# Adding the attention mask in VectorE's maximum instead of in a TensorE matmul

## What was changed

The scores are negated by turning the sign of q's scale at the start, and the masks are kept in f32 with their sign turned too. The mask matmuls and the bf16 identity go. For each of the four groups of a window, one VectorE instruction adds the mask to the scores, writes the sum to the probabilities' buffer in SBUF, and finds its minimum, which is the negated maximum. ScalarE's exponential then works in place in SBUF, with scale -1. TensorE may write the next scores into a bank once VectorE has read it, rather than once the exponentials are done; VectorE in turn waits for the probabilities' buffer to be free.

```diff
@@ -115,9 +115,8 @@
         x1 = sb("x1", [128, NT, H])
 
 
-        ident_bf = sb("ident_bf", [128, 128], bf16)
         masks_in = sb("masks_in", [128, 3, 2 * WIN])
-        masks = sb("masks", [128, 3, 2 * WIN], bf16)
+        masks = sb("masks", [128, 3, 2 * WIN])
         tabs = sb("tabs", [128, 2, 2, 2, DH])
         scales = sb("scales", [128, LAYERS, 2, DH])
         cos_t = sb("cos_t", [128, LAYERS, 2, 2, DH])
...
@@ -365,6 +364,8 @@
                 po.memset(xa3[i][0:1, 0, H:], 0.0)
             po.memset(hh[:, :, :], 1.0).then_inc(s["f_zeroed"], 1)
             po.wait_ge(s["f_loaded"], FL)
+            po.tensor_scalar(scales[:, :, 0, :], scales[:, :, 0, :], -1.0, None, MUL).then_inc(s["q_negated"], 1)
+            po.wait_ge(s["q_negated"], 1)
             q = DH // 2
             for l in range(LAYERS):
                 for k in range(2):
...
@@ -738,12 +739,7 @@
                 pe.wait_ge(s["kt_out"], 2 * n + pair + 1)
                 if n or pair:
 
-                    pe.wait_ge(s["exp_done"], 4 * n + 2 * pair)
-                for b in range(2):
-                    n_keys = keys(2 * pair + b).stop
-                    pe.matmul(heads4(b)[:, :, 0:n_keys], ident_bf[:, :],
-                              masks[:, min(2 * pair + b, 1), 0:n_keys].unsqueeze(1).to_broadcast([128, 4, n_keys]),
-                              start=True, stop=False)
+                    pe.wait_ge(s["max_ready"], 4 * n + 2 * pair)
                 for h in range(4):
                     for b in range(2):
                         w = 2 * pair + b
...
@@ -753,7 +749,7 @@
                             rows = slice(DH * e, DH * e + DH)
                             to = WIN * place(w, e)
                             ins = pe.matmul(heads4(b)[to:to + WIN, h, 0:n_keys], qt[sl][rows, h, WIN * w:WIN * w + WIN],
-                                            kt[sl][rows, h, key:key + n_keys], start=False, stop=(h == 3))
+                                            kt[sl][rows, h, key:key + n_keys], start=True, stop=True)
                         if h == 3:
                             ins.then_inc(s["score_ready"], 1)
 
...
@@ -918,8 +914,7 @@
             ac.wait_ge(s["bias_out"], 1)
             for l in range(LAYERS):
                 ac.activation(w1[:, l, :], w1[:, l, :], ACT.Copy, scale=ln_gb[:, 0, l:l + 1])
-            ac.copy(masks[:, :, :], masks_in[:, :, :])
-            ac.copy(ident_bf[:, :], ident[:, :]).then_inc(s["w1_scaled"], 1)
+            ac.activation(masks[:, :, :], masks_in[:, :, :], ACT.Copy, scale=-1.0).then_inc(s["w1_scaled"], 1)
 
             def rms_squares(i):
 
...
@@ -1008,11 +1003,9 @@
 
             def exps(n, w):
                 ac.wait_ge(s["max_ready"], 4 * n + w + 1)
-                if n or w >= 2:
-
-                    ac.wait_ge(s["p_turned"], 4 * n + w - 1)
                 for h in range(4):
-                    ins = ac.activation(pm[w % 2][:, h, keys(w)], heads4(w % 2)[:, h, keys(w)], ACT.Exp, bias=nmx[w % 2][:, h:h + 1],
+                    p = pm[w % 2][:, h, keys(w)]
+                    ins = ac.activation(p, p, ACT.Exp, bias=nmx[w % 2][:, h:h + 1], scale=-1.0,
                                         accum_out=rs[w % 2][:, h:h + 1])
                 ins.then_inc(s["exp_done"], 1)
 
...
@@ -1377,7 +1370,15 @@
 
             def maxima(n, w):
                 ve.wait_ge(s["score_ready"], 4 * n + w + 1)
-                ve.tensor_reduce(nmx[w % 2][:, :], heads4(w % 2)[:, :, keys(w)], AX.X, MAX, negate=True).then_inc(s["max_ready"], 1)
+                if n or w >= 2:
+
+                    ve.wait_ge(s["p_turned"], 4 * n + w - 1)
+                    ve.wait_ge(s["exp_done"], 4 * n + w - 1)
+                for h in range(4):
+                    ins = ve.tensor_tensor_reduce(pm[w % 2][:, h, keys(w)], heads4(w % 2)[:, h, keys(w)],
+                                                  masks[:, min(w, 1), keys(w)], 1.0, 3e38, ADD, MIN,
+                                                  nmx[w % 2][:, h:h + 1])
+                ins.then_inc(s["max_ready"], 1)
 
             def inv_sums(n, w):
                 ve.wait_ge(s["exp_done"], 4 * n + w + 1)
```

More of the change, by code:

```diff
@@ L38, in build @@
 def build(nc, t, out):
-    f32, bf16 = mybir.dt.float32, mybir.dt.bfloat16
+    f32 = mybir.dt.float32
     ALU, ACT, AX = mybir.AluOpType, mybir.ActivationFunctionType, mybir.AxisListType
@@ L221, in build @@
           x_staged gates_turned gates_added gw_scaled osq_ready mix_step on_ready mean_ready csq_ready
-          x1_ready f_loaded tabs_ready w1_ready w1_scaled bias_out f_zeroed xf_turned fm_ready
+          x1_ready f_loaded q_negated tabs_ready w1_ready w1_scaled bias_out f_zeroed xf_turned fm_ready
           proj sq_out v_out ss_step rn_ready ss_ready sum_ready c_ready s_ready rot_ready qk_turned qt_out
@@ L1512, in step @@
                     gated(o, 0)
+            ve.wait_ge(s["w1_scaled"], 1)
             ve.wait_ge(s["tabs_ready"], 1)
```

## What the kernel has to compute

```python
q = l2norm(q) * qs
k = l2norm(k) * ksc
q, k = rotary_xpos(q, k)
# ... within local_attention; bq is q * 8 in windows of 64, bk and bv hold the window before and the window itself
sim = jnp.einsum('bhwid,bhwjd->bhwij', bq, bk)
mask = (i < j) | (i > j + WINDOW) | (j == -1)
sim = jnp.where(mask, -jnp.finfo(sim.dtype).max, sim)
attn = jax.nn.softmax(sim, axis=-1)
out = jnp.einsum('bhwij,bhwjd->bhwid', attn, bv)
```

## Where the time went without the edit

| | |
|---|---|
| time, median of 3 runs | 515.66 us (514.51 to 516.73) |
| the profiled execution's own time | 516.47 us |
| its span in the profile | 514.7 us |
| TensorE matmuls (PE), busy | 432.1 us (84%) |
| TensorE weight loads (PEld), busy | 296.7 us (58%) |
| VectorE (DVE), busy | 366.4 us (71%) |
| ScalarE (ACT), busy | 365.5 us (71%) |
| GpSimd (POOL), busy | 298.9 us (58%) |
| mean granted TensorE clock | 0.898 |

### One profiled run, no edit

One profiled execution on the slowest core, in us unless ns is written; L12 is line 12 of the kernel. 1 busy time (PEld: TensorE's weight loads), 2 busy tenths in 40 slices (PEclk: granted clock), 3 DMA queues, 4 the chain that ended last, 5 costly groups with the idle time before them and its releaser, 6 DMA issues.

```text
span 514.7 us, 12637 instructions
## 1 busy us (share of the span) xinstructions
PE 432.1 (84%) x4568; PEld 296.7 (58%) x4568; DVE 366.4 (71%) x884; ACT 365.5 (71%) x1092; POOL 298.9 (58%) x248
## 2 busy tenths in 40 slices
PE   3996878246889999999999998999899998987843
PEld 1554554113466666767666676766667675765622
DVE  1785665776867778787877878787787878795332
ACT  1951223635878898989889898988889898887500
POOL 2355444327657676675767666586868677684210
PEclk9855577867999999999999999999999999999865
DMA  8600000000000000000000000000000000000000
GB/s 275 254 0 3 3 3 3 1 0 1 1 6 5 6 4 3 6 3 7 5 4 5 4 4 5 6 4 5 14 4 15 4 15 4 18 14 5 14 13 11
DMA packets 10255, 9.69 MB, mean 19 GB/s; under 512 B 5456, under 2 KB 8400, under 8 KB 10064
## 3 DMA queue, kind: packets, MB, share of 16 engines
q1 hardware_dynamic: 10192, 8.88, 5.3%
HBM read 6.78 MB, written 1.05 MB: 15 GB/s over the span
## 4 chain that ended last, share of the span: by engine, by line
PE 28%; DVE 21%; ACT 18%; issue 14%; DMA 12%; POOL 4%; SPq 2%; DVEq 0%; ACTq 0%; POOLq 0%; PEldq 0%
DMA xa<-xa 10%; ACT pm L1015 6%; PE bank L811 5%; DVE ss L1365 4%; DVE nmx L1380 4%; PE bank L719 3%; ACT pt L1023 3%; PE bank L790 2%; DVE h_var L1405 2%; ACT gl L1056 2%; SPq L336 2%; PE bank L780 2%; PE bank L542 1%; DVE ss L1368 1%; PE bank L731 1%
## 5 line engine op out<-in xcount | busy, mean ns | idle before, releaser
L435 POOL TENSOR_TENSOR rn<-ss,minus_half 128x16 f32<-128x16 f32 x32 | 92.9, 2903 | 21.7 <-DVE ss L1368 21.6
L719 PE MATMUL bank<-wqkv,fm 128*128 128x512 f32 x192 | 101.8, 627 | 3.6 <-DVE rot L1344 2.3
L428 POOL TENSOR_TENSOR rot<-rot,rot_s 128x1024 f32<-128x1024 f32 x32 | 75.5, 2359 | 43.3 <-DVE rot_s L1357 43.3
L1015 ACT ACTIVATE pm<-bank,nmx 128x128 f32<-128x128 f32 (+1 forms) x256 | 87.4, 364 | 8.0 <-DVE nmx L1380 8.0
L444 POOL TENSOR_TENSOR pm<-pm,rr 128x256 f32<-128x256 f32 (+1 forms) x64 | 59.7, 933 | 48.2 <-DVE rr L1384 48.2
L811 PE MATMUL bank<-h_n,w 128*128 128x256 f32 (+1 forms) x192 | 56.0, 417 | 5.4 <-DVE hh L1422 4.4
L780 PE MATMUL bank<-pt,vt 128*64 128x64 f32 (+1 forms) x1024 | 43.8, 226 | 17.9 <-ACT pt L1023 17.9
L780 PEld LDWEIGHTS bank<-pt,vt 128*64 128x64 f32 (+1 forms) x1024 | 35.5, 136 | 38.4 <-issue 27.0
L1015 ACT ACTIVATION_READ_ACCUMULATOR pm<-bank,nmx 128x1 f32 x256 | 55.6, 217 | 0.0
L1357 DVE TENSOR_TENSOR rot_s<-bank,sin_t 128x256 f32<-128x256 f32 x128 | 47.7, 413 | 8.7 <-ACT qk_sq L995 8.7
L1422 DVE SCALAR_TENSOR_TENSOR hh<-bank,b,gl 128x256 f32<-128x256 f32 (+1 forms) x48 | 23.1, 481 | 41.2 <-ACT gl L1056 41.2
(11 more groups left out here) (204 smaller groups left out, 859.2 us busy)
## 6 DMA issues: line engine op xcount, KB each, us to landing
wqkv<-in_wqkv SPq DMA_DIRECT2D x1, 1536.0 KB, 8.2
x_fm<-in_x_fm SPq DMA_DIRECT2D x4, 256.0 KB, 5.3
out_x<-x_tok SPq DMA_DIRECT2D x8, 128.0 KB, 1.8
xa<-xa SPq DMA_DIRECT2D x32, 31.8 KB
w<-in_w SPq DMA_DIRECT2D x1, 682.0 KB, 5.0
wo_sb<-in_wo SPq DMA_DIRECT2D x1, 512.0 KB, 8.8
w<-in_w SPq DMA_DIRECT2D x1, 384.0 KB, 9.9
tabs<-in_c_tabs SPq DMA_DIRECT2D x1, 256.0 KB, 4.9
```

What stands on the lines that cost most here:

```text
L428: po.tensor_tensor(rot[tile][:, :, :, :], rot[tile][:, :, :, :], rot_s[tile][:, :, :, :], ADD).then_inc(s["sum_ready"], 1)
L435: po.tensor_tensor(rn[tile][:, :], ss[tile][:, :], minus_half[:, :], POW).then_inc(s["rn_ready"], 1)
L719: pe.matmul(bank[4 + k % 2][:, :], fm[sl][:, 128 * tile:128 * tile + 128], wqkv[:, l, INNER * kind:INNER * kind + INNER], start=True, stop ...
L1015: ins = ac.activation(pm[w % 2][:, h, keys(w)], heads4(w % 2)[:, h, keys(w)], ACT.Exp, bias=nmx[w % 2][:, h:h + 1], accum_out=rs[w % 2][:, ...
```

## A guess before measuring

It took a loop of waits through VectorE, a DMA, VectorE, ScalarE and TensorE to bind. +1.4 to +2.1 us per pass, a third absorbed, became +1.2 us, times 16 about +19 us: 535 us, range 512 to 552.

## Measured

Change in run time: +4.3%.

The changed kernel takes 537.52 us (median of 4 runs, 536.32 to 539.24) against 515.09 us for the kernel before in the same comparison. The ratio is 1.0429, with a 95% interval of 1.04 to 1.0457: 22.4 us slower. The profiled execution's span is 537.4 us, its mean granted TensorE clock 0.888 (0.898 before).

What follows compares the result with a forecast made beforehand.

Steps and rivals of the forecast that it cites:

- TensorE's masks: Pipelined loop: removing four mask matmuls frees about 1 us of TensorE per pass, 16 us in all, mostly lengthening a wait.
- strongest way to the other side: Pipelined loop: TensorE's order binds, VectorE's idle time swallows longer maxima; about 500 us; chance of faster by over 0.5% 0.14.
- VectorE's longer maxima: Reductions on the chain become four instructions each: +0.8 to +1.4 us for the first two, +0.5 for the later window.
- The exponential from SBUF: ScalarE on the chain: four exponentials reading SBUF cost at most 0.5 us more per pass, probably 0.15.
- Other idle time should absorb a third: Chain per pass: other idle time takes up a third of the added +1.4 to +2.1 us, leaving +1.2 us.
- the forecast of +1.2 us per step: Whole chain in each of 16 passes: net added time after idle time absorbs a third, about +19 us in all.
- the one that the prediction named: Attention and feed-forward loop: waits through VectorE, a DMA, VectorE, ScalarE and back to TensorE bind; TensorE idles 1.32 us.

## Afterwards

### Why the prediction came out right, and which of its steps failed

The main cause of the 22.4 us: the change took work from an engine that did not set the step and put more on the loop of waits that did. That loop runs through VectorE, then a DMA and GpSimd side by side, then VectorE, ScalarE and TensorE. A step of it grew from 22.45 to 23.56 us in the first half of the pipeline and from 23.12 to 24.40 us in the second, where the clock stayed up. With the falls of the clock removed the kernel was still 1.0324 of before, which is 16.7 us of 515; about 5 us more came from the TensorE clock. Of the 1.11 us in the first half, VectorE's four instructions for each reduction are worth 0.75 us, the exponential's reading of SBUF 0.31 us, and a new wait for a free buffer 0.05 us.

- **TensorE's masks are worth nothing.** The prediction said that the 1 us of mask matmuls per step would only lengthen a later wait of TensorE. Shown: with the mask matmuls taken out and nothing else changed, so that nothing was masked at all, the time was 1.0018 of before (0.9995 to 1.004), and the step stayed at 22.45 us, though PE's busy time fell by 12.4 us. The prediction's strongest way to the other side, that TensorE's order binds and the kernel takes about 500 us, is ruled out.
- **VectorE's longer maxima lie on the loop.** Predicted: +0.8 to +1.4 us for windows 0 and 1, at 0.2 to 0.27 us an instruction, and +0.5 us for window 2. This term was mis-sized, too high: it took all eight instructions of windows 0 and 1 as long as one of 128 columns, though window 0 has 64, and it counted their lengths, not the time from one start to the next. The instructions last 0.20 to 0.29 us, but one starts 0.14 us (64 columns) or 0.21 us (128) after the other, the read of the accumulator included. The stretch with windows 0 and 1 grew by 0.48 us (2.67 to 3.15); from the start of window 2's maxima to its first exponential it went from 0.71 to 0.96 us, +0.25. With the exponential back on PSUM and four probability buffers instead of two, so that little but these instructions was left of the change, the step was 23.20 us, 0.75 us over before. That run lacked the mask in the exponential, and had TensorE's masks gone.
- **The exponential from SBUF.** Predicted: probably 0.15 us, for the four of window 2. Those cost 0.14 us (3.24 against 3.10 us up to V). Two more groups of four were left out of the sum. Those of window 0 stand ahead of ScalarE's squares that VectorE and behind it GpSimd wait for, and window 2's maxima came about 0.14 us later for it (2.76 against 2.62 us behind the DMA). Those of window 3 stand ahead of ScalarE's copy for the feed-forward, worth 0.04 us (the stretch behind V was 9.99 against 9.95 us with four buffers). With four probability buffers the step was 23.51 us with the exponential from SBUF and 23.20 us with it from PSUM, so the source is worth 0.31 us in all. The Trainium skill, "VectorE: DVE Perf Modes", section "The TRN2 errata — SBUF-src ops pay a fixed extra latency per instruction", gives ScalarE 224 cycles of fixed cost from SBUF and 172 from PSUM at 1.2 GHz; an estimate of the difference from these figures is 43 ns. The trace agrees with that difference: from the start of one exponential to the next it is 0.387 us on average against 0.344.
- **"Other idle time should absorb a third."** This step failed: hardly anything was absorbed. Window 2's maxima began 9.73 us behind the last gated product of the feed-forward before and 10.29 us after. Of these 0.56 us, 0.14 are window 0's exponentials, so 0.42 of the 0.48 us that VectorE had added for windows 0 and 1 came through. From there to the multiplication with V the 0.25 and the 0.14 us for window 2 came through in full (2.85 to 3.24 us). That the forecast of +1.2 us per step met the measured 1.1 is luck, two errors that cancel: VectorE's terms too high, and a third taken off for nothing. Nor was the loop the one that the prediction named, with a DMA alone ahead of window 2's maxima: GpSimd stands there too (the timelines below).
- **The TensorE clock was not foreseen.** The wait ahead of V grew from 1.02 to 2.32 us, and behind it, in some steps (5 between 180 and 450 us), the granted clock fell from 1.00 to 0.50 (1.2 GHz) for about 3 us, which made the step 0.6 to 1.3 us longer. With six idle matmuls put into that wait, no fall was left there and the time went from 1.0429 to 1.0324 of before. The difference is 5.4 us.

What stands ahead of window 2's maxima is seen in the timelines of VectorE and GpSimd, of the kernel before and then of the one after:

```profile
288.93 2.36 POOL L428 TENSOR_TENSOR rot<-rot,rot_s 128x1024 f32<-128x1024 f32 x1 [2.44 <-DVE rot_s L1357]
...
291.00 0.32 DVE L1368 TENSOR_SCALAR ss<-ss 128x16 f32<-128x16 f32 x1
...
291.24 1.04 POOL L444 TENSOR_TENSOR pm<-pm,rr 128x512 f32<-128x512 f32 x1
291.50 0.81 DVE L1405 TENSOR_SCALAR h_var<-h_mv 128x2 f32<-128x2 f32 x1
```

```profile
300.82 1.05 POOL L445 TENSOR_TENSOR pm<-pm,rr 128x512 f32<-128x512 f32 x1
300.92 0.98 DVE L1361 TENSOR_SCALAR ss<-ss 128x16 f32<-128x16 f32 x1
...
302.09 0.17 DVE L1406 TENSOR_SCALAR h_var<-h_mv 128x2 f32<-128x2 f32 x1
```

`ss` belongs to the norms of q and k, `h_var` to the statistics of the feed-forward's input; GpSimd's `rot` is the end of the rotary part and `pm` the multiplication of window 1's probabilities with the inverse sums. A small VectorE instruction, 0.17 us elsewhere, lasted here until the multiplication `pm` had ended. In every step between 180 and 450 us of each kernel timed, either `ss` or `h_var` ended 0.02 to 0.04 us behind that multiplication. In most steps GpSimd began the two pieces, which run back to back, 6.43 us behind the last gated product before, and 6.42 or 6.43 us where VectorE had its four instructions and the exponential read PSUM: the longer maxima of windows 0 and 1 did not move it. They moved the DMA and, behind it, `ss`. Before, `ss` started 0.24 us ahead of the multiplication, and only `h_var` sat through it. After, `ss` started 0.10 us behind and sat through it, and three instructions still came behind. In the first of the changed kernel's steps looked at, `ss` still started just ahead (at 180.35 us, 0.17 us long; the multiplication at 180.38), and window 2's maxima came 0.35 us sooner behind the gated product than in its usual step. So the 0.48 us counted almost in full because of which instruction met the multiplication. No run moved one of them by itself, so this part is read from the timelines and not shown by an experiment.

The time came out at 537.5 us against the 535 predicted, inside the range of 512 to 552.

A wait that the change brought in, VectorE's for a free probability buffer, was a suspect too. With four buffers instead of two the changed kernel took 1.0391 of before (1.0361 to 1.0421) against 1.0429 (1.04 to 1.0457), and a step lost 0.05 us in the first half of the pipeline and 0.22 us in the second: it is a small part at most. It is not harmless, though. With the exponential reading PSUM again it was in the way: VectorE stood 0.27 us per step, and 0.70 us where the mask matmuls were still ahead of the transpose that it waited for, and that kernel was the slowest of all, 540.8 us. So behind that new wait the masks' removal did pay, 0.44 us per step (23.99 against 23.55 us), where in the kernel before it paid nothing.

Open: what the change would cost with VectorE's `ss` placed behind the maxima of window 2, or ahead of GpSimd's multiplication, was not tried.

### What to carry to other kernels

An engine that is busy for 95% of a stretch need not set its length. Look for the one wait in the step, ask which way the freed time lies from it, and add what the change puts on the loop that ends in that wait. Take off for slack only what a named wait on that loop can take up, and look at what the delayed instructions will then meet: here `ss`, 0.48 us later, came to start behind GpSimd's multiplication instead of ahead of it. On such a loop one reduction over four groups can beat four instructions over one each, even if these also do an addition that another engine did before: here four took 0.92 us for the one of about 0.6 to 0.7. The Trainium skill, "VectorE: DVE Perf Modes", section "Rules for kernel authors", has it as "Minimize op *count*, not sems". The trace agrees. When work leaves TensorE, look at the granted clock behind the wait that grows, and count its fall as a cost of the change.

### What the runs showed of the hardware

- The mean durations hide what an exponential from SBUF costs. Between 200 and 440 us those of 128x128 took 383 ns from PSUM and 391 ns from SBUF, and the accumulator reads even got shorter, 218 to 189 ns; but from one start to the next it was 0.34 to 0.36 against 0.38 to 0.40 us. Where instructions overlap, starts are to be compared, not durations.
- VectorE's fused add and minimum comes as two records, the instruction (286 ns for 128x128, 213 ns for 128x64) and a read of its accumulator (81 ns); the read hides behind the next instruction, which starts at the same time, 0.21 us (0.13 to 0.15 us for 128x64) after the start of the one before.
- The granted clock fell in some steps and not in others with the same wait: between 180 and 450 us five times in the changed kernel, with waits of 1.95 to 2.5 us before V, twice with four buffers and waits of about the same length, four times in each kernel with the exponential from PSUM and the mask matmuls gone, with waits of 2.0 to 2.4 us, twice with waits of 1.60 us and a second one of 0.43 us close behind (masks kept, exponential from PSUM), and not at all with a wait of 1.56 us (masks out) or one filled down to 0.98 us. What decides between two like steps the runs do not show.
- A VectorE TENSOR_SCALAR on a few columns in SBUF took 0.17 us where it ran by itself and up to 0.98 us where GpSimd's multiplication of 128x512 had begun ahead of it; it then ended 0.02 to 0.04 us behind the multiplication.
